# Pool's row scatters wait for TensorE's shared products in a recurrence and mixture-of-experts kernel

**Trace summary.** One profiled execution on the slowest core, in us unless ns is written; L12 is line 12 of the kernel. 1 busy time (PEld: TensorE's weight loads), 2 busy tenths in 40 slices (PEclk: granted clock), 3 DMA queues, 4 the chain that ended last, 5 costly groups with the idle time before them and its releaser, 6 DMA issues.

```text
span 388.7 us, 9072 instructions
## 1 busy us (share of the span) xinstructions
PE 359.1 (92%) x2632; PEld 271.4 (70%) x2633; DVE 197.3 (51%) x413; ACT 237.0 (61%) x453; POOL 98.9 (25%) x91
## 2 busy tenths in 40 slices
PE   7979999989994379999999999999999999999991
PEld 6758899979882058887666666666666666666661
DVE  0599999978981349993423323233332323333310
ACT  2878888998743047775465666555566665566640
POOL 1100100000487702220012333322233333223332
PEclk9999999999998559999999999999999999999997
DMA  7999999533354403335499999999999989999992
GB/s 229 428 430 430 420 389 334 165 43 55 97 165 124 146 33 107 95 93 120 105 140 163 151 162 149 152 148 149 148 158 147 155 155 149 146 152 152 156 138 35
DMA packets 133244, 67.21 MB, mean 173 GB/s; under 512 B 115424, under 2 KB 129888, under 8 KB 131936
## 3 DMA queue, kind: packets, MB, share of 16 engines
q1 hardware_dynamic: 125936, 57.73, 60.4%
q0 software_dynamic: 6864, 9.11, 15.2%
q10 hardware_dynamic: 416, 0.00, 0.1%
HBM read 23.68 MB, written 16.53 MB: 103 GB/s over the span
## 4 chain that ended last, share of the span: by engine, by line
PE 89%; issue 5%; DMA 2%; ACT 2%; SPq 0%; POOL 0%; ACTq 0%; POOLq 0%
PE z L1124 25%; PE py L1260 24%; PE py L1248 12%; PE z L1136 10%; PE z L1153 8%; PE z L1087 4%; PE z L1055 2%; PE px L1098 1%; DMA space<-x_cols 1%; PE py L1055 1%; DMA out<-space 1%; PE z L1068 1%; ACT space L956 0%; ACT x L878 0%; POOL out L511 0%
## 5 line engine op out<-in xcount | busy, mean ns | idle before, releaser
L956 ACT ACTIVATE space<-z,tile_scales 128x512 f32<-128x512 f32 x105 | 71.1, 678 | 74.5 <-PE z L1124 37.1
L1260 PE MATMUL py<-w_slots,space 128*128 x888 | 103.5, 273 | 0.7 <-ACT space L989 0.7
L1124 PE MATMUL z<-w_slots,x 128*128 x444 | 101.8, 379 | 0.6 <-issue 0.5
L1260 PEld LDWEIGHTS py<-w_slots,space 128*128 128x128 f16 x888 | 86.6, 98 | 19.4 <-issue 1.0
L511 POOL DMA_INDIRECT out<-space x37 | 58.0, 1567 | 157.6 <-DMA out<-space 68.5
L1124 PEld LDWEIGHTS z<-w_slots,x 128*128 128x128 f16 x444 | 43.4, 98 | 46.2 <-issue 2.0
L658 DVE SCALAR_TENSOR_TENSOR space<-space,tile_scales 128x512 f16<-128x512 f32 x52 | 38.9, 751 | 62.1 <-ACT space L959 50.7
L658 DVE SCALAR_TENSOR_TENSOR recurrence_w<-space,tile_scales,recurrence_w 128x512 f16<-128x512 f32 x38 | 28.6, 751 | 69.8 <-ACT recurrence_w L959 59.9
L1136 PE MATMUL z<-x,w_slots 128*128 128x256 f16 x384 | 46.8, 277 | 6.7 <-issue 5.1
L490 POOL DMA_INDIRECT sorted_rows<-states_rows,space x32 | 35.0, 1094 | 65.8 <-issue 44.2
L1136 PEld LDWEIGHTS z<-x,w_slots 128*128 128x128 f16 x384 | 37.9, 100 | 13.2 <-issue 8.3
(11 more groups left out here) (127 smaller groups left out, 238.6 us busy)
## 6 DMA issues: line engine op xcount, KB each, us to landing
w_slots<-weights SPq DMA_DIRECT2D x8, 2048.0 KB, 31.9
sorted_rows<-pad_row SPq DMA_DIRECT2D x1, 5070.0 KB, 59.4
w_slots<-weights SPq DMA_DIRECT2D x2, 1024.0 KB, 9.6
space<-x_rows SPq DMA_DIRECT2D x8, 256.0 KB
out<-space SPq DMA_DIRECT2D x8, 256.0 KB
space<-x_cols SPq DMA_DIRECT2D x3, 512.0 KB, 9.1
x<-sorted_rows SPq DMA_TRANSPOSE x39
space<-recurrence_w SPq DMA_TRANSPOSE x38
```

Of the source, the lines that this page charges most:

```text
L956: nc.scalar.activation(hidden[:, p, h * BANK:(h + 1) * BANK], Z[p][h][:], ACT.Silu, scale=tile_scale(g, 0)).then_inc(hidden_ok, 1)
L1124: last = nc.tensor.matmul(Z[u % 2][h][:], x16[:, u, x_part, k], weight(f, k * HID + h * BANK, BANK, part), start=k == 0 and x_part == 0 an ...
L1260: last = nc.tensor.matmul(PY[p][:, 0:D], hiddenT[:, p, low, q], weight(f, MATRIX + q * D, D, part), start=q == 0 and not low and part == 0 ...
```

**Old kernel.**

| | us |
|---|---|
| median of 3 runs | 390.1 |
| the profiled execution's own time | 390.68 |
| its span in the profile | 388.7 |
| PE busy | 359.1 (92%) |
| ACT busy | 237.0 (61%) |
| DVE busy | 197.3 (51%) |
| POOL busy | 98.9 (25%) |

**Computes.**

```python
def step(prev_h, xp_t):                    # xp = x @ Wx + b
    next_h = jnp.tanh(xp_t + prev_h @ Wh)
...
shared = silu(x_flat @ shared_w1.T) @ shared_w2.T
gate_logits = x_flat @ gate_w.T
top_k_gates, top_k_idx = jax.lax.top_k(gate_logits, 2)
top_k_gates = jax.nn.softmax(top_k_gates, axis=1)
gates = gates.at[arange(T)[:, None], top_k_idx].set(top_k_gates)
h = jnp.einsum('td,ehd->teh', x_flat, experts_w1)
expert_out = jnp.einsum('teh,edh->ted', silu(h), experts_w2)
selected = jnp.einsum('ted,te->td', expert_out, gates)
x + (shared + selected)
```

**Modification.** Each of Pool's 16 row tiles gets one more wait, ahead of its wait for `row_in`. Row tile 0 waits for up product 5, row tile 1 for down product 3, row tile 2 for up product 6, row tile 3 for down product 4, and so on to row tile 14 for up product 12 and row tile 15 for down product 10.

```diff
 AHEAD = 2
+ROWS_FROM = 3
 PAIRS = TILES // 2
...
             for t in range(TILES):
+                if t % 2:
+                    waited(down_mm, ROWS_FROM + t // 2 + 1)
+                else:
+                    waited(up_mm, (ROWS_FROM + AHEAD + t // 2 + 1) * HALVES)
                 waited(row_in[t % RING], 16 * (t // RING + 1))
                 for k in range(TOP):
                     nc.gpsimd.indirect_dma_start(
```

**Forecast.** The prediction took TensorE to set the pace where the change acts, losing about 20.7 us beside Pool's scatters. 390.1 - 20.7 + 4 = 373.4 us; predicted 373.5 us, range 368 to 386.

**Outcome.** New time over old: 0.9581, so faster.

The changed kernel takes 373.79 us (median of 10 runs, 371.42 to 378.89), the kernel before 390.03 us beside it. The ratio is 0.9581, with a 95% interval of 0.9546 to 0.9615: 16.2 us, or 4.2%, faster. One of the 10 runs, the one of 378.89 us, was in a slower state that some executions of any kernel fall into, and the ratio leaves it out. The profiled execution took 372.58 us, its span is 370.6 us, 18.1 us under that of before.

The account below looks back on a forecast made before the run.

Parts of the forecast that it names:

- 20.7 us are lost between 117.26 and 145.84 us, as "issue": TensorE's 28.58 us stretch holds three products' work, 7.86 us; about 20.7 us lost with no semaphore wait shown.
- The scatters cause the trickle.: TensorE's slow matmuls coincide with Pool's back-to-back scatters, 102.47 to 137 us; read as the cause, though no row proves it.
- TensorE's instruction supply is held up.: Reading of TensorE's 20.7 us loss: its instructions arrive late while Pool keeps issuing scatters.
- At full pace the rate is nearly the old one, so the shortage may begin.: Each row's two scatters, 2.5 us together, are tied to one 2.62 us product, so TensorE's shortage may well still begin.
- Then the products stretch, Pool has to wait, and the supply recovers.: Once TensorE slows, the new waits hold Pool, so a shortage lasts only a few microseconds; two or three hiccups, 4 us together.
- The first row tile starts 1.7 us later, and the weight bounds are still in time.: Off the path: Pool's first row starts after the up product ending at 104.16; weight bounds behind it should be in time.
- The last row goes out no later against TensorE's work.: Last row's scatters start by 165.5 us, against 167.37 before; six products, 15.7 us, remain before the first expert product.
- The sum: Whole-kernel forecast: 390.1 - 20.7 + 4 = 373.4 us.
- a rest of 4 us: Allowance for loss remaining on TensorE after the change: two or three short hiccups, 4 us together.

**Why the prediction was right, and what it had wrong.**

The change makes each of Pool's 16 row tiles (two scatters each) wait for one of TensorE's shared products; up and down products alternate there, 24 matmuls and 2.62 us each at full pace. The kernel went from 390.03 to 373.79 us, ratio 0.9581 (0.9546 to 0.9615). **The main cause: before, Pool issued 24 scatters in a burst, most of them 1.27 us apart, and from 118 to 139 us TensorE trickled beside them (a matmul or a few, then up to 1.8 us of nothing), which cost 20.7 us. Now the trickle lasts 4 us and costs 2.1 us, with 1.3 us more later. In the kernel as changed it is the first wait that does this, by starting the scatters 2.9 us later against TensorE's work: with that wait alone the kernel took 374.31 us.** The granted clock fell to 0.50, the lower of its two levels, in the trickle before and stays at 1.00 after.

- *20.7 us are lost between 117.26 and 145.84 us, as "issue".* The size is right, the reading is not quite. The first of the three products in that stretch is a whole one, and of the 20.7 us 14.1 are "issue". The rest is matmuls that took longer: single ones at up to 0.40 us and, after the last gap, 13 in 2.93 us and 24 in 3.55 us, the clock still granted at 0.50.
- *The scatters cause the trickle.* Right. With the burst held until after down product 7, TensorE ran without a gap up to the burst, and the trickle moved with it, to 153 to 178 us (391.64 us).
- *TensorE's instruction supply is held up.* Not supported. TensorE's signals were late as well: VectorE stood 11.65 us for a product that had ended, ScalarE 18.61 us. And the 16 KB blocks on the instruction queue that feeds TensorE came when they were due by its place in the program: before, one came at 140.7 us, some 17 matmuls into down product 6; with a memset after each scatter, where nothing was starved, the same block came at 122.3 us, also some 17 matmuls into it. The Trainium skill, in "Runtime: NRT & Kernel Launch", section "Instruction fetch mechanics", says that the sequencer fetches blocks of 256 instructions ahead over a DMA queue of its own; the block sizes agree, and a late block is not what these traces show. What slows both TensorE's issue and its signals was not isolated; the signals were late first, one by 3.3 us before TensorE's first gap.
- *At full pace the rate is nearly the old one, so the shortage may begin.* Right in that it began, at 120.9 us, and the size allowed for it, 4 us, is close to the 3.3 us that the chain shows. But the rate is not the old one: two scatters were taken at 2.5 us, and beside a busy VectorE the 16 row tiles took 51.4 us, 3.2 us each, more than the 2.62 us of a product.
- *Then the products stretch, Pool has to wait, and the supply recovers.* This step failed for the kernel as changed, though the throttle is real. At 3.2 us for a row tile Pool fell further and further behind its waits, and from row tile 1 on they never held it by more than 0.15 us. What the change did in the trace was to start the burst 2.9 us later against TensorE's work; with the first wait alone the kernel took 374.31 us. With only the other 15 waits it took 372.04 us, and there they did bind: at the pause of 1.72 us the trickle ended. With the burst at 129 us, such waits cut a trickle of 24 us to some 4.5 us (395.53 us, as the last rows then came too late). With waits that are met long before, it stayed at 390.41 us.
- *The first row tile starts 1.7 us later, and the weight bounds are still in time.* Near enough: it started 2.9 us later against TensorE's work, and VectorE took up the bounds without a gap.
- *The last row goes out no later against TensorE's work.* Wrong, at no cost. The last scatter ended 11.6 us ahead of the first expert product before (168.33 to 179.90), 5.8 us after (157.18 to 162.96). With a memset after each scatter that margin was the bound: 4.6 us from the last scatter's end to the expert product, and 10.85 us of standing still.

Why so little decides between 3 us and 22 us of loss: what keeps the trickle going is Pool's cadence, the spacing of its scatters. With a memset of 0.22 us and a wait for it after each scatter there was no trickle in the 57 us until TensorE had to wait for the sorted rows. Where the scatters had come about 1.3 us apart without a break, TensorE's first gap followed 6.4 to 8.3 us later (before: 110.67 and 118.40 us; five kernels), and so did the second stumble of the kernel after (149.59 and 157.16 us); the two later groups of four scatters before, 5 us each, caused none. In the kernel without a memset it is the work of VectorE that slows Pool: beside it a scatter takes up to 1.96 us, with VectorE idle 0.96. Once TensorE is late, VectorE has nothing to do, Pool scatters at its fastest, and TensorE stays late until the burst is over. With the later start TensorE stumbled only in down product 6, and the late signal of down product 5 got through at 121.05 us; VectorE had its output and two weight splits to do, two scatters stretched to 1.80 and 1.73 us, and TensorE recovered. Before, it stumbled in up product 8, and that signal reached VectorE only at 132.4 us. The cadence is shown by an experiment, though not apart from the wait for the memset; this last link, from VectorE's work to the recovery, is read from the traces. The Trainium skill, in "SBUF — State Buffer", section "SBUF: two separate sides", has such a link from VectorE to Pool: scatters' descriptors are written by Pool's cores, which some VectorE operations lock out. The lengths of 0.96 and up to 1.96 us fit that; which operation does it was not tested.

The sum came out at 373.4 us against 373.79 because both of its terms had the right size: the loss of 20.7 us, and a rest of 4 us against 3.3. The second was luck in part: it was allowed for because Pool would wait and the supply recover, and in the kernel as changed Pool hardly waited. The closeness to 0.4 us is luck too: in the two profiled executions the spans differ by 18.1 us, the medians by 16.2.

**What to carry to other kernels.**

A stream of indirect DMAs from Pool is not free for TensorE just because the DMA engines are half idle: look for stretches in which TensorE is given "issue" gaps and its consumers wait for products that had ended. Keep such a stream from running at its fastest, for instance by waits that bind when TensorE falls behind, and then look at the end of the stream: spread too thin, it becomes the path itself. When a change of timing helps, try its parts one by one; here the first wait alone and the others alone each gave the whole gain, by two different ways.

**What the runs showed of the hardware.**

- Pool's scatters of 128 rows of 1,040 bytes, 1.27 us apart in the kernel before, slowed TensorE to one matmul in 0.7 to 2.1 us, although the DMA share was only 0.30; with a memset and a wait for it after each, 1.48 us apart or more, they did not slow it at all.
- The trickle did not begin at once but 13 to 24 us into the burst (before: 102.5 and 118.4 us; with only the 15 later waits: 103.5 and 116.9 us; burst held back: 129.2 and 153.4 us). Where Pool paused for 1.7 to 2.0 us it ended there; in the kernel after it ended without a pause.
- TensorE's signals came late in the trickle: VectorE started 15.1 us after the last matmul of down product 5 (117.26 to 132.40 us), ScalarE some 20 us after the first half of up product 8 (119.7 to 139.54 us).
- The granted clock fell from 1.00 to 0.50 in the long trickle, and was 1.00 in the trickle of 4 us of the kernel after.
- A scatter took 0.96 us with VectorE idle, and 0.96 to 1.96 us beside a busy one (kernels before and after).
